# A three-layer graph network on one core: z1 transposed in VectorE blocks and by DMA through DRAM, source scores spread by DMA, the mix two units ahead, g1 and beta1 folded into W1 and b1

## The chip, the core and the metric

The kernel runs on 1 of the 8 cores of one Trainium2 chip. The core has TensorE (PE, matrix products into PSUM), VectorE (DVE), ScalarE (ACT), GpSimd (POOL), and SyncE (SP), which here issues most DMAs. Each engine runs its own instructions in order; semaphores tie them together. SBUF and PSUM have 128 partitions; ScalarE, VectorE and TensorE reach PSUM, DRAM is reached by DMA alone. The metric is device time in microseconds (us), a median of several executions.

## The reference

There are 64 graphs of 128 nodes with 256 features. Three layers follow one another, and a residual norm closes:

```python
mask = adj + eye > 0
for l in range(3):
    si = x @ attn_w[l, :d];  sj = x @ attn_w[l, d:]
    scores = si[:, :, None] + sj[:, None, :] + attn_b[l]
    scores = where(scores >= 0, scores, 0.2 * scores)
    attn = softmax(where(mask, scores, -inf), axis=-1)
    h = layernorm(x + attn @ x, g1[l], beta1[l])
    ff = gelu(h @ W1[l] + b1[l]) @ W2[l] + b2[l]        # 256 -> 1024 -> 256
    x = layernorm(h + ff, g2[l], beta2[l])
return plain_layernorm(x_input + x)
```

All of it is fp32.

## The kernel before

X, all 64 graphs, stays in SBUF for the whole run. A unit is 4 graphs of one layer (512 tokens), so there are 3 x 16 = 48 units, numbered u or t. Matrix products are split into a rounded high part and a low part, and three products (high-high, high-low, low-high) are added in PSUM: `x_hi`/`x_lo`, `pt_hi`/`pt_lo`, `ht_hi`/`ht_lo`, `act_hi`/`act_lo`, and the weights `w1_hi`/`w1_lo`, `w2_hi`/`w2_lo`.

One unit takes this way. VectorE takes the dot products of X with the two attention vectors (`token_dots`, L717), which gives source scores `neg_sj` and target scores `neg_si`, both one column per graph. TensorE spreads the source scores along the rows by four transposes (`spread_scores`, L980). `compare` (L735) turns the adjacency into 0 or 1, and GpSimd's `offsets` (L427) makes of it `neg_si` plus a large number where there is no edge. VectorE adds the two (`masked_scores`, L745), takes the leaky minimum and the row minimum (`leaky_minimum`, L750 and L753); ScalarE takes the exponentials (`softmax_numerators`, L583), which needs a change of its function table; TensorE transposes the probabilities (`transpose_probs`, L989), ScalarE and VectorE split them (`pt_high` L592, `pt_low` L771), and X is split beside (`x_high` L574, `x_low` L765). `mix_neighbours` (L970) is the product with X, `add_mix` (L782) scales it by the inverse row sums and adds X. Layer norm 1 follows: `statistics1` (L792), `aggregate1` (L800), four small GpSimd instructions (`scales1`, L464 to L469), and `normalise1` on ScalarE (L597), which gives z1. TensorE transposes z1 by eight transposes (`transpose_z`, L1011), ScalarE multiplies by g1, adds beta1 and rounds (`h_high`, L617 and L623), VectorE takes the low part (`h_low`, L813). Then the MLP: `first_product` (L1029, L1033) in 8 chunks c of 128 hidden units, each with gelu and rounding on ScalarE (`gelu`, L630, L633) and the low part on VectorE (`act_low`, L821), through three PSUM banks `ps_hid`, so that chunk c waits for the low part of chunk c-3; `second_product` (L1050 to L1055) graph by graph, the first graph following the low parts of all 8 chunks. GpSimd makes the residual q = z1 g1 + beta1 + b2 in two passes (L505, L512). `add_mlp` (L831) adds, layer norm 2 follows (`statistics2`, `aggregate2`, `scales2`, `normalise2` L597), and GpSimd multiplies X by g2 and adds beta2 (`scale_x` L285, `shift_x` L290).

The order is written by hand. Step t runs the MLP of unit t on all engines; beside it stand the mix and the norm 1 of unit t+1, the scores of unit t+2, the dots of unit t+3 and the norm 2 of unit t-1. Each engine's list of a step is the function `step` in its block, and `run_steps` calls it 48 times and some more, mostly in loops. In steps 1 to 8 and 17 to 24 GpSimd also splits a piece of the next layer's weights (`split_piece`). From step 34 on the last layer's units also get the closing norm (`add_input` L863, `statistics3`, `aggregate3`, `normalise3` on GpSimd L485), and SP loads the input again and stores the output.

SP's queue per step before: the adjacency of unit t+3 (L309), weight pieces, in the last layer an input load and an output store.

## Time and profile before

| | |
|---|---|
| time, median of 3 (lowest to highest) | 1297.09 us (1296.25 to 1297.32) |
| the profiled execution: its own time, its span | 1296.4 us, 1294.6 us |
| busy PE, ACT, DVE, POOL | 1241.7, 1068.2, 1011.7, 841.1 us |
| mean granted TensorE clock | 0.988 of full speed |
| DMA | 64.25 MB, 50 GB/s on the mean |

The span runs from the first instruction to the last of the profiled execution. Busy times of different engines overlap, so they don't add up. The chain of waits is followed back from the last instruction, and tells which engine set the end. A windows view gives the busy time of each engine in a stretch: where one is as long as the stretch, that engine never waited. In a timeline the second column is an instruction's duration; two VectorE instructions in a row overlap by some 0.1 us, since the next begins while the last drains. A duration far above its form's usual one is a wait inside the instruction.

### The profile page before, as it was taken

The page shows a single profiled execution, that of the slowest core. Times are in us where ns is not written, and L with a number is a line of the kernel's source. Part 1 is how long each engine was busy: PE and PEld are TensorE (multiplying, and loading weights), DVE is VectorE, ACT ScalarE, POOL GpSimd, SP SyncE. Part 2 cuts the span into 40 slices and gives each one's busy share as a digit, 9 for nine tenths or more (in the row PEclk, how much of TensorE's full clock was granted, in tenths as well). Part 3 has the DMA queues.
Part 4 walks back from the last instruction along what each step waited for, and adds up shares of the span by engine and source line. Part 5 has one row for each costly group of instructions (what it writes and reads, how often), then busy time and mean ns, then how long its engine had stood idle before and what let it go on. Part 6 is the DMA issues. An engine that isn't in the chain of part 4 may idle for free.

```text
span 1294.6 us, 28014 instructions
## 1 busy us (share of the span) xinstructions
PE 1241.7 (96%) x8256; PEld 1135.8 (88%) x8256; DVE 1011.7 (78%) x2794; ACT 1068.2 (83%) x1917; POOL 841.1 (65%) x940
## 2 busy tenths in 40 slices
PE   1799999999999999999999999999999999999993
PEld 1799999999989998999899989998999999999983
DVE  5677877787777777877877777778898899889766
ACT  1788888888888888888888888888888888888871
POOL 3547666766566556666675656565677777777766
PEclk9799999999999999999999999999999999999997
DMA  8800100010000231100100000030111111111111
GB/s 230 278 26 25 49 25 25 27 31 9 8 8 16 74 139 40 35 24 26 41 32 9 8 16 8 9 132 24 41 42 41 65 57 41 41 65 57 50 49 65
DMA packets 69814, 64.25 MB, mean 50 GB/s; under 512 B 7169, under 2 KB 60161, under 8 KB 69761
## 3 DMA queue, kind: packets, MB, share of 16 engines
q1 hardware_dynamic: 63008, 59.52, 14.1%
q10 hardware_dynamic: 6752, 4.08, 1.1%
q8 instruction: 26, 0.43, 0.1%
q14 instruction: 28, 0.22, 0.1%
HBM read 46.81 MB, written 16.78 MB: 49 GB/s over the span
## 4 chain that ended last, share of the span: by engine, by line
PE 95%; ACTq 1%; POOL 1%; DVE 1%; ACT 1%; issue 0%; DMA 0%; POOLq 0%; DVEq 0%; SPq 0%
PE ps_hid L1029 28%; PE ps_mlp L1055 14%; PE ps_mlp L1050 14%; PE ps_mlp L1051 14%; PE ps_hid L1033 14%; PE ps_mix L970 5%; PE ps_mix L1011 3%; PE ps_scores L989 2%; PE ps_scores L980 2%; ACTq L644 1%; POOL w_raw L485 0%; POOL scratch L467 0%; DMA out_dram<-w_raw 0%; DVE stats L792 0%; DVE dot_junk L717 0%
## 5 line engine op out<-in xcount | busy, mean ns | idle before, releaser
L1050 PE MATMUL ps_mlp<-w_hi,act_hi 128*128 128x256 f32 x1536 | 384.2, 289 | 0.0
L1051 PE MATMUL ps_mlp<-w_lo,act_hi 128*128 128x256 f32 x1536 | 372.4, 281 | 0.0
L821 DVE TENSOR_TENSOR act_lo<-ps_hid,act_hi 128x512 fp32r<-128x512 f32 x384 | 258.2, 683 | 139.8 <-ACT act_hi L633 136.2
L630 ACT ACTIVATE ps_hid<-ps_hid,b_cols 128x512 f32<-128x512 f32 x384 | 254.2, 662 | 114.7 <-PE ps_hid L1033 88.2
L1051 PEld LDWEIGHTS ps_mlp<-w_lo,act_hi 128*128 128x128 f32 x1536 | 289.6, 189 | 0.1
L1050 PEld LDWEIGHTS ps_mlp<-w_hi,act_hi 128*128 128x128 f32 x1536 | 289.2, 188 | 0.1
L1029 PE MATMUL ps_hid<-ht_hi,w_hi 128*128 128x512 f32 x768 | 241.9, 396 | 1.9 <-ACT ht_hi L623 1.9
L1029 PE MATMUL ps_hid<-ht_hi,w_lo 128*128 128x512 f32 x768 | 242.0, 396 | 0.0
L1033 PE MATMUL ps_hid<-ht_lo,w_hi 128*128 128x512 f32 x768 | 240.4, 394 | 0.0
L633 ACT ACTIVATE act_hi<-ps_hid 128x512 fp32r<-128x512 f32 x384 | 230.2, 600 | 12.1
L285 POOL TENSOR_TENSOR X<-X,g_rows 128x1024 f32 (+1 forms) x46 | 110.6, 2404 | 193.9 <-ACT X L597 193.9
L1055 PE MATMUL ps_mlp<-w_hi,act_lo 128*128 128x256 f32 x1536 | 213.9, 282 | 0.0
L1055 PEld LDWEIGHTS ps_mlp<-w_hi,act_lo 128*128 128x128 f32 x1536 | 195.6, 188 | 0.0
L1033 PEld LDWEIGHTS ps_hid<-ht_lo,w_hi 128*128 128x128 f32 x768 | 145.2, 189 | 34.3
L1029 PEld LDWEIGHTS ps_hid<-ht_hi,w_lo 128*128 128x128 f32 x768 | 145.3, 189 | 34.0
L1029 PEld LDWEIGHTS ps_hid<-ht_hi,w_hi 128*128 128x128 f32 x768 | 138.7, 189 | 27.2 <-issue 2.2
L467 POOL TENSOR_TENSOR scratch<-scratch,minus_half 128x4 f32<-128x4 f32 x112 | 147.1, 1314 | 9.3
L427 POOL TENSOR_SCALAR offset<-offset,neg_si 128x128 f32<-128x128 f32 x192 | 71.9, 375 | 124.6 <-DVE offset L735 110.9
L792 DVE BATCH_NORM_STATS2 stats<-res 128x6 f32<-128x256 f32 x384 | 133.9, 410 | 0.0
L505 POOL TENSOR_TENSOR q<-z,g_rows 128x1024 f32<-128x1024 f32 x48 | 115.5, 2407 | 10.4 <-DVE res L831 10.4
L512 POOL TENSOR_TENSOR q<-q,c_rows 128x1024 f32<-128x1024 f32 x48 | 118.3, 2464 | 0.0
L290 POOL TENSOR_TENSOR X<-X,beta_rows 128x1024 f32 (+1 forms) x46 | 110.5, 2403 | 7.7 <-POOL X L285 6.9
(71 smaller groups left out, 2000.8 us busy)
## 6 DMA issues: line engine op xcount, KB each, us to landing
adj_in<-in_adj_dram SPq DMA_DIRECT2D x47, 256.0 KB, 2.8
w_raw<-in_x_dram SPq DMA_DIRECT2D x15, 512.0 KB, 3.4
out_dram<-w_raw SPq DMA_DIRECT2D x15, 512.0 KB, 3.3
X<-in_x_dram SPq DMA_DIRECT2D x1, 6144.0 KB, 24.9
w_raw<-in_L_gnn_W_dram SPq DMA_DIRECT2D x4, 1024.0 KB, 11.8
w_parts<-piece_hi SPq DMA_DIRECT2D x16, 256.0 KB, 2.1
w_parts<-w_raw SPq DMA_DIRECT2D x16, 256.0 KB, 2.1
w_raw<-in_L_gnn_W_dram ACTq DMA_DIRECT2D x2, 1024.0 KB, 10.1
```

The lines of the kernel that those rows point to most:

```text
L467: pool.tensor_tensor(rstd, var, minus_half[:, :], ALU.pow).then_inc(norm_step, 1)
L505: pool.tensor_tensor(by_graph(q[:, :]), by_graph(z1[:, :]), rows4(g1_rows, u), ALU.mult).then_inc(q_step, 1)
L512: pool.tensor_tensor(by_graph(q[:, :]), by_graph(q[:, :]), rows4(c1_rows, u), ALU.add).then_inc(q_step, 1)
L630: act.activation(ps_hid[c % 3][:, :], ps_hid[c % 3][:, :], ACT.Gelu, bias=col(b1_cols, u, c)).then_inc(gelu_done, 1)
L633: act.activation(act_hi[:, c, :], ps_hid[c % 3][:, :], ACT.Copy).then_inc(act_hi_done, 1)
L792: dve.bn_stats(stats[:, b, :], src(b)).then_inc(stats_done, 1)
L821: dve.tensor_tensor(act_lo[:, c, :], ps_hid[c % 3][:, :], act_hi[:, c, :].bitcast(F32), ALU.subtract).then_inc(act_lo_done, 1)
L1029: pe.matmul(dst, w[:, k, cols], ht_hi[:, k, :], start=(n + k == 0), stop=False)
L1033: last = pe.matmul(dst, w1_hi[:, k, cols], ht_lo[:, k, :], start=False, stop=(k == KD - 1))
L1050: pe.matmul(dst, act_hi[:, c, tok], w2_hi[:, c, :], start=(c == 0), stop=False)
L1051: pe.matmul(dst, act_hi[:, c, tok], w2_lo[:, c, :], start=False, stop=False)
L1055: last = pe.matmul(dst, act_lo[:, c, tok], w2_hi[:, c, :], start=False, stop=(c == KF - 1))
```

## The change

Six things change together.

- **z1's transposes leave TensorE** (but for unit 0). VectorE transposes z1 in 32 x 32 blocks (`z_blocks`), SP stores the result to DRAM (`store_z`, 512 KB) and loads it back in four quarters with the blocks in their places (`load_z`), ScalarE rounds it (`z_high`), VectorE takes the low part (`z_low`).
- **The source scores are spread by DMA** (but for unit 0): SP stores `neg_sj` to DRAM element by element (512 pieces of 4 bytes) and loads it back to all partitions (`spread_sj`, `sj_rows`, 256 KB). `masked_scores` now reads `sj_rows` in SBUF in place of PSUM.
- **The inverse row sums and the residual go into the probabilities**: `walk` makes prob/rowsum + identity before the transpose, so `add_mix` goes, and statistics and `normalise1` read the mix in PSUM.
- **g1 and beta1 are folded**: W1's rows are scaled by g1 before the split (`scale_w1`), beta1 W1 is added to b1 at the start by 48 narrow matmuls (`fold_beta1`), so ScalarE's affine pass of `h_high` goes.
- **Everything in front of the MLP moves one unit ahead**: step t now has the mix of unit t+2, the scores of t+3, the dots of t+4, and the mix stands behind all eight chunks in place of between the second and the third. The residual is written over X one step ahead (`residual(t + 1)`), no longer to q.
- **Orders within a step change** on all engines, as the pieces below show.

The diff, cut to what moves the work of a step:

```diff
...
+            def spread_sj(u):
+                sp.wait_ge(dots_done, 2 * G * u + 2 * G)
+                sp.dma_start(sj_parts.rearrange("b i -> i b"), neg_sj[:, :]).then_inc(sj_stored, 16)
+                sp.wait_ge(sj_stored, 16 * u)
+                sp.wait_ge(neg_scores_done, u)
+                sp.dma_start(sj_rows[:, :], sj_parts.rearrange("(o b) i -> o (b i)", o=1).broadcast_to([P, T])
+                             ).then_inc(sj_in, 16)
+                hold(sp, sj_in, 16 * u)
...
+            def store_z(u):
+                sp.wait_ge(z1_blocks_done, u)
+                sp.dma_start(z_parts, z1_blocks[:, :]).then_inc(z1_stored, 16)
+            def load_z(u):
+                sp.wait_ge(z1_stored, 16 * u)
+                sp.wait_ge(zt_lo_done, u)
+                quarters = z_parts.rearrange("(a s) (c n) -> c s a n", a=C, c=C)
+                for c in range(C):
+                    sp.dma_start(zt_raw[c * Q:(c + 1) * Q, :, :, :].rearrange("p a n r -> p a (n r)"),
+                                 quarters[c]).then_inc(zt_in, 16)
+                hold(sp, zt_in, 16 * C * u)
...
-                    hold(sp, adj_landed, 16 * t + 48)
+                    load_adj(t + 4)
...
+                    store_piece(*piece)
                 if last_of is not None:
-                    load_parts(last_of + 1)
+                    load_w1_half(last_of + 1, 0)
+                    load_w1_half(last_of + 1, 1)
+                if mix:
+                    store_z(t + 2)
+                    load_z(t + 2)
+                if dots:
+                    hold(sp, adj_landed, 16 * t + 64)
+                    spread_sj(t + 4)
+                if last_of is not None:
+                    load_w2(last_of + 1)
...
+            def residual(u):
...
+                hold(pool, z1_done, G * u + G)
+                pool.tensor_tensor(by_graph(xg(u)), by_graph(z1[:, :]), rows4(g1_rows, u), ALU.mult
                                    ).then_inc(q_step, 1)
...
                 hold(pool, q_step, 2 * u + 1)
-                pool.tensor_tensor(by_graph(q[:, :]), by_graph(q[:, :]), rows4(c1_rows, u), ALU.add
+                pool.tensor_tensor(by_graph(xg(u)), by_graph(xg(u)), rows4(c1_rows, u), ALU.add
                                    ).then_inc(q_step, 1)
...
+                if close:
+                    scales2(t - 1)
+                if scores:
+                    offsets(t + 3)
+                if ahead:
+                    residual(t + 1)
                 if piece is not None:
                     split_piece(*piece)
-                if scores:
-                    offsets(t + 2)
-                if mix:
-                    scales1(t + 1)
...
-                if close:
-                    scales2(t - 1)
-                if mlp:
-                    shift_residual(t)
                 if out:
                     normalise3(t - 2)
+                if mix:
+                    scales1(t + 2)
...
-            def h_high(u):
...
+            def z_high(u):
...
+                                   ps_mlp[:, :, :].rearrange("p i (n a r) -> p (i n) a r", n=G, a=C), ACT.Copy
+                                   ).then_inc(zt_hi_done, 1)
+                else:
+                    hold(act, zt_in, 16 * C * u)
+                    act.wait_ge(hid_mm, KF * u)
+                    act.activation(zt_hi[:, :, :, :], zt_raw[:, :, :, :], ACT.Copy).then_inc(zt_hi_done, 1)
...
-                    x_high(t + 2)
-                if mix:
-                    normalise1(t + 1)
-                if scores:
-                    softmax_numerators(t + 2)
-                if mix:
-                    h_high(t + 1)
-                if scores:
-                    pt_high(t + 2)
+                    softmax_numerators(t + 3)
+                    x_high(t + 3)
+                if ahead:
+                    z_high(t + 1)
                 if close and update:
                     normalise2(t - 1)
                 if mix:
+                    normalise1(t + 2)
+                if scores:
+                    pt_high(t + 3)
+                if ahead:
...
+                    dve.wait_ge(sj_in, 16 * u)
...
+                dve.tensor_tensor(neg_scores[:, :], ps_scores[:, :] if first else sj_rows[:, :], offset[:, :], ALU.add
+                                  ).then_inc(neg_scores_done, 1)
...
+            def walk(u):
                 dve.wait_ge(prob_done, G * u + G)
-                need(dve, res1_done, G * u)
+                need(dve, walk_done, G * u)
                 dve.reciprocal(row_inv[:, :], row_sum[:, :]).then_inc(row_inv_done, 1)
+                dve.wait_ge(row_inv_done, u + 1)
+                for b in range(G):
+                    tok = slice(b * N, (b + 1) * N)
+                    dve.scalar_tensor_tensor(prob[:, tok], prob[:, tok], row_inv[:, b:b + 1], ident[:, :], ALU.mult,
+                                             ALU.add).then_inc(walk_done, 1)
...
-            def add_mix(u, i):
...
+            def z_blocks(u):
+                dve.wait_ge(z1_done, G * u + G)
+                need(dve, z1_stored, 16 * (u - 1))
+                dve.transpose(z1_blocks[:, :].rearrange("p (c n r) -> p c n r", c=C, n=G * KD),
+                              z1[:, :].rearrange("p (n c s) -> p c n s", n=G * KD, c=C)).then_inc(z1_blocks_done, 1)
...
+                    dve.tensor_tensor(zt_lo[:, :, :, :], zt_raw[:, :, :, :],
+                                      zt_hi[:, :, :, :].bitcast(F32), ALU.subtract).then_inc(zt_lo_done, 1)
...
-                    dve.tensor_tensor(res2[:, i * T:(i + 1) * T], ps_mlp[:, i, :], q[:, i * T:(i + 1) * T], ALU.add
-                                      ).then_inc(res2_done, 1)
+                    dve.tensor_tensor(res2[:, i * T:(i + 1) * T], ps_mlp[:, i, :],
+                                      X[:, bass.ds(group(u) * GD + i * T, T)], ALU.add).then_inc(res2_done, 1)
...
                 if close:
                     add_mlp(t - 1)
                 low(0)
...
+                if close:
                     statistics2(t - 1)
                 low(1)
...
                 if close:
                     aggregate2(t - 1)
+                low(2)
+                if scores:
+                    compare(t + 3)
+                low(3)
...
+                low(4)
+                if scores:
+                    masked_scores(t + 3)
+                low(5)
+                if scores:
+                    leaky_minimum(t + 3)
+                low(6)
...
+                low(7)
                 if mix:
...
+                    statistics1(t + 2)
+                    aggregate1(t + 2)
                 if out:
                     add_input(t - 2)
...
+                    statistics3(t - 2)
+                    aggregate3(t - 2)
                 if scores:
...
+                    walk(t + 3)
+                if ahead:
+                    z_low(t + 1)
+                if scores:
+                    x_low(t + 3)
                 if before_last:
                     scale_x(dve, t - 1)
                     shift_x(dve, t - 1)
+                if dots:
+                    token_dots(t + 4, 0)
+                if mix:
+                    z_blocks(t + 2)
                 if scores:
...
+                    pt_low(t + 3)
                 if dots:
...
+                    token_dots(t + 4, 1)
...
-            def spread_scores(u):
...
-            def transpose_z(u):
...
-                    mix_neighbours(t + 1)
-                if mlp:
-                    for c in range(2, KF):
-                        first_product(t, c, first_of)
-                if scores:
-                    spread_scores(t + 2)
+                    mix_neighbours(t + 2)
                 if mlp:
                     second_product(t, 0, first_of)
                     second_product(t, 1)
-                if mix:
-                    transpose_z(t + 1)
+                if scores:
+                    transpose_probs(t + 3)
                 if mlp:
                     second_product(t, 2)
-                if scores:
-                    transpose_probs(t + 2)
...
```

On VectorE, and beside it on GpSimd, around the masked scores of a straight step (step 1; the loops have the same order). VectorE before, names as above:

```order
L821 TENSOR_TENSOR act_lo<-ps_hid,act_hi 128x512 [waits act_hi_done] x3
L745 TENSOR_TENSOR neg_scores<-ps_scores,offset 128x512 [waits prob_done,offset_done,scores_mm]
L765 TENSOR_TENSOR x_lo<-X,x_hi 128x1024 [waits mix_mm,x_hi_done]
L750 SCALAR_TENSOR_TENSOR neg_scores<-neg_scores 128x512 [waits neg_scores_done]
L753 TENSOR_REDUCE neg_max<-neg_scores 128x4 [waits leaky_done]
```

VectorE after, where L836 is `masked_scores`, L842 and L845 `leaky_minimum`, and L924 `act_low`:

```order
L924 TENSOR_TENSOR act_lo<-ps_hid,act_hi 128x512 [waits act_hi_done] x2
L836 TENSOR_TENSOR neg_scores<-sj_rows,offset 128x512 [waits prob_done,offset_done,sj_in]
L924 TENSOR_TENSOR act_lo<-ps_hid,act_hi 128x512 [waits act_hi_done]
L842 SCALAR_TENSOR_TENSOR neg_scores<-neg_scores 128x512 [waits neg_scores_done]
L845 TENSOR_REDUCE neg_max<-neg_scores 128x4 [waits leaky_done]
L924 TENSOR_TENSOR act_lo<-ps_hid,act_hi 128x512 [waits act_hi_done] x2
```

GpSimd after, where L541 ends `scales2`, L486 is `offsets`, L577 and L580 are `residual`, L524 and L526 a weight piece:

```order
L541 TENSOR_TENSOR scratch<-scratch 128x4 [waits norm2_step]
L486 TENSOR_SCALAR offset<-offset,neg_si 128x128 [waits neg_si_done,blocked_done]
L486 TENSOR_SCALAR offset<-offset,neg_si 128x128 x3
L577 TENSOR_TENSOR X<-z,g_rows 128x1024 [waits z1_done,c1_done]
L580 TENSOR_TENSOR X<-X,c_rows 128x1024 [waits q_step]
L524 CAST piece_hi<-w_raw 128x512 [waits w1_scaled]
L526 TENSOR_TENSOR w_raw<-w_raw,piece_hi 128x512 [waits piece_hi_done]
```

The masked scores moved from behind the last low part to between the fifth and the sixth, and wait for `sj_in` in place of TensorE; `residual` follows right behind `offsets`, where the two passes of q had stood apart.

On VectorE at the end of a step, before:

```order
L753 TENSOR_REDUCE neg_max<-neg_scores 128x4 [waits leaky_done]
L759 RECIPROCAL row_inv<-row_sum 128x4 [waits res1_done,prob_done]
L717 SCALAR_TENSOR_TENSOR dot_junk,si_raw<-X,wi_rows 128x256 [waits scores_mm,dots_done,neg_si_done,x_in_rest]
L717 SCALAR_TENSOR_TENSOR dot_junk,si_raw<-X,wi_rows 128x256 [waits dots_done] x3
L717 SCALAR_TENSOR_TENSOR dot_junk,neg_sj<-X,wj_rows 128x256 [waits dots_done] x4
L722 TENSOR_SCALAR neg_si<-si_raw,bias_attn 128x4 [waits offset_done,dots_done]
L813 TENSOR_TENSOR ht_lo<-ps_mix,ht_hi 128x1024 [waits hid_mm,ht_hi_done]
L771 TENSOR_TENSOR pt_lo<-ps_scores,pt_hi 128x512 [waits mix_mm,pt_hi_done]
```

And after, where L851 and L855 are `walk`, L910 `z_low`, L862 `x_low`, L802 the dots, L899 `z_blocks`, L868 `pt_low`:

```order
L851 RECIPROCAL row_inv<-row_sum 128x4 [waits walk_done,prob_done]
L855 SCALAR_TENSOR_TENSOR prob<-prob,row_inv,ident 128x128 [waits row_inv_done]
L855 SCALAR_TENSOR_TENSOR prob<-prob,row_inv,ident 128x128 x3
L910 TENSOR_TENSOR zt_lo<-zt_raw,zt_hi 128x1024 [waits zt_hi_done]
L862 TENSOR_TENSOR x_lo<-X,x_hi 128x1024 [waits mix_mm,x_hi_done]
L802 SCALAR_TENSOR_TENSOR dot_junk,si_raw<-X,wi_rows 128x256 [waits dots_done,neg_si_done,x_in_rest]
L802 SCALAR_TENSOR_TENSOR dot_junk,si_raw<-X,wi_rows 128x256 [waits dots_done] x3
L899 STREAM_TRANSPOSE z_blocks<-z 128x1024 [waits z1_stored,z1_done]
L868 TENSOR_TENSOR pt_lo<-ps_scores,pt_hi 128x512 [waits mix_mm,pt_hi_done]
L802 SCALAR_TENSOR_TENSOR dot_junk,neg_sj<-X,wj_rows 128x256 [waits dots_done,sj_stored]
L802 SCALAR_TENSOR_TENSOR dot_junk,neg_sj<-X,wj_rows 128x256 [waits dots_done] x3
L809 TENSOR_SCALAR neg_si<-si_raw,bias_attn 128x4 [waits offset_done,dots_done]
```

The block transpose now stands between the two halves of the dots, behind `walk`, `z_low` and `x_low`.

On SP in the first steps, before (L320 and L321 are raw weights, L309 the adjacency, L328 and L331 a weight piece):

```order
L321 DMA w_raw<-in_L_gnn_W_dram 128x8x256
L309 DMA adj_in<-in_adj_dram 128x4x128 [waits blocked_done]
L328 DMA w_parts<-piece_hi 128x512 [waits piece_hi_done,adj_landed]
L331 DMA w_parts<-w_raw 128x512 [waits piece_lo_done]
L309 DMA adj_in<-in_adj_dram 128x4x128 [waits blocked_done]
```

And after, step 1 in full (L320 is the adjacency, L339 and L342 the piece, L374 `store_z`, L382 `load_z`, L364 and L367 `spread_sj`):

```order
L320 DMA adj_in<-in_adj_dram 128x4x128 [waits blocked_done,sj_in]
L339 DMA w_parts<-piece_hi 128x512 [waits piece_hi_done]
L342 DMA w_parts<-w_raw 128x512 [waits piece_lo_done]
L374 DMA z_parts<-z_blocks 128x1024 [waits z1_blocks_done]
L382 DMA zt_raw<-z_parts 32x4x256 [waits zt_lo_done,z1_stored]
L382 DMA zt_raw<-z_parts 32x4x256 x3
L364 DMA sj_parts<-neg_sj 128x4x1 [waits dots_done,adj_landed,zt_in]
L367 DMA sj_rows<-sj_parts 128x512 [waits neg_scores_done,sj_stored]
```

Each of SP's new DMAs waits for the one in front of it, and the spread for the landed quarters of z.

## Rows read from the trace of the kernel before

**Rows 1.** The page: busy us by engine, and the chain that ended last.

```profile
PE 1241.7 (96%) x8256; PEld 1135.8 (88%) x8256; DVE 1011.7 (78%) x2794; ACT 1068.2 (83%) x1917; POOL 841.1 (65%) x940
...
PE 95%; ACTq 1%; POOL 1%; DVE 1%; ACT 1%; issue 0%; DMA 0%; POOLq 0%; DVEq 0%; SPq 0%
```

**Rows 2.** Windows: length, busy PE, PEld, DVE, ACT, POOL, granted clock, DMA.

```profile
41.80:43.50 1.70, 1.70 (x4) 1.41 (x5) 1.70 (x4) 1.67 (x3) 1.70 (x2) 0.50 1.10 348
610.60:636.30 25.70, 25.70 (x173) 23.57 (x172) 19.94 (x56) 22.32 (x41) 17.08 (x19) 1.00 0.09 31
```

**Rows 3.** TensorE's timeline, one middle unit: start, duration in us, line.

```profile
602.67 1.04 PE L1011 MATMUL ps_mix<-ident,z 128*128 128x128 f32 x8
603.46 0.36 PE L1050 MATMUL ps_mlp<-w_hi,act_hi 128*128 128x256 f32 x1
...
606.39 0.60 PE L989 MATMUL ps_scores<-ident,prob 128*128 128x128 f32 x4
606.74 0.36 PE L1050 MATMUL ps_mlp<-w_hi,act_hi 128*128 128x256 f32 x1
...
622.25 0.60 PE L980 MATMUL ps_scores<-ident,neg_sj 128*128 128x128 f32 x4
622.60 0.36 PE L1050 MATMUL ps_mlp<-w_hi,act_hi 128*128 128x256 f32 x1
```

**Rows 4.** Timelines of VectorE and GpSimd, instructions that stand side by side.

```profile
58.24 2.40 POOL L512 TENSOR_TENSOR q<-q,c_rows 128x1024 f32<-128x1024 f32 x1
...
59.14 2.60 DVE L765 TENSOR_TENSOR x_lo<-X,x_hi 128x1024 fp32r<-128x1024 f32 x1
...
43.14 2.39 POOL L505 TENSOR_TENSOR q<-z,g_rows 128x1024 f32<-128x1024 f32 x1
...
43.49 2.31 DVE L717 SCALAR_TENSOR_TENSOR dot_junk<-X,wi_rows 128x256 f32<-128x256 f32 x1
...
1121.84 0.47 POOL L469 TENSOR_TENSOR scratch<-scratch 128x4 f32<-128x4 f32 x1
```

**Rows 5.** Groups of VectorE by form: busy us, mean ns of one, idle before.

```profile
L821 DVE TENSOR_TENSOR act_lo<-ps_hid,act_hi 128x512 fp32r<-128x512 f32 x384 | 258.2, 683 | 139.8 <-ACT act_hi L633 136.2
...
L792 DVE BATCH_NORM_STATS2 stats<-res 128x6 f32<-128x256 f32 x384 | 133.9, 410 | 0.0
...
L765 DVE TENSOR_TENSOR x_lo<-X,x_hi 128x1024 fp32r<-128x1024 f32 x48 | 70.3, 1464 | 2.1 <-ACT x_hi L574 2.1
...
L717 DVE SCALAR_TENSOR_TENSOR dot_junk<-X,wi_rows 128x256 f32<-128x256 f32 x144 | 54.8, 433 | 10.4 <-DMA bias_attn<-in_L_gnn_attn_b_dram 7.4 <-issue 1.8
```

**Rows 6.** The same view, ScalarE.

```profile
L597 ACT ACTIVATE z<-res,scratch 128x256 f32<-128x256 f32 x192 | 99.5, 592 | 6.4 <-POOL scratch L469 6.4
...
L583 ACT ACTIVATE prob<-neg_scores,neg_max 128x128 f32<-128x128 f32 x192 | 74.8, 391 | 1.5 <-DVE neg_max L753 1.0
...
L583 ACT ACT_TABLE_LOAD x46 | 59.0, 1283 | 0.8
...
L574 ACT ACTIVATE x_hi<-X 128x1024 fp32r x36 | 37.9, 1052 | 0.0
```

**Rows 7.** The same view, GpSimd.

```profile
L467 POOL TENSOR_TENSOR scratch<-scratch,minus_half 128x4 f32<-128x4 f32 x112 | 147.1, 1314 | 9.3
...
L505 POOL TENSOR_TENSOR q<-z,g_rows 128x1024 f32<-128x1024 f32 x48 | 115.5, 2407 | 10.4 <-DVE res L831 10.4
...
L427 POOL TENSOR_SCALAR offset<-offset,neg_si 128x128 f32<-128x128 f32 x192 | 71.9, 375 | 124.6 <-DVE offset L735 110.9
...
L485 POOL TENSOR_SCALAR w_raw<-w_raw,scratch 128x256 f32<-128x256 f32 x60 | 33.3, 570 | 2.7 <-POOL scratch L469 2.2
```

**Rows 8.** DMA issues: engine, count, KB each, median us from issue to landing.

```profile
adj_in<-in_adj_dram SPq DMA_DIRECT2D x47, 256.0 KB, 2.8
...
out_dram<-w_raw SPq DMA_DIRECT2D x15, 512.0 KB, 3.3
...
g_cols<-in_L_gnn_g_dram ACTq DMA_DIRECT2D x2, 1.5 KB, 4.7
```

389 lines of the change are left out of this document (221 added, 168 removed).

## The prediction

> **What bounds the kernel now.** I read the page first. TensorE is busy 1241.7 us of a span of 1294.6, and 95% of the chain that ended last is TensorE [rows 1]. Then windows of one unit in the middle: over 25.70 us TensorE is busy for 25.70, VectorE for 19.94, ScalarE for 22.32, GpSimd for 17.08 [rows 2]. So a middle step costs what TensorE's instructions cost, 25.7 us, and the other engines have 3.4 to 8.6 us of room each. The timeline of TensorE shows what the transposes take there [rows 3]. Last I looked for the places where VectorE and GpSimd hinder each other, since the change moves work on both [rows 4].
>
> **What is taken from TensorE.** From the start of the z1 transposes to the next matmul 0.79 us pass (602.67 to 603.46), and from the spread's to the next 0.35 (622.25 to 622.60); after each, the first matmul of another kind takes 0.36 in place of 0.28, some 0.08 more [rows 3]. That is 1.31 us a unit. The transposes of the probabilities (606.39 to 606.74) stay. 47 of 48 units are rid of the two: 62 us, 1235 in all, if TensorE stays the one that is waited for. A step would then take 24.4 us. ScalarE loses the affine pass, VectorE loses `add_mix` and gains `walk` and the block transpose, about even.
>
> **What it adds: a port that two engines share.** A VectorE instruction with two operands in SBUF stands still while GpSimd runs a long one. The split of X at 59.14 took 2.60 us: GpSimd's add ran from 58.24 to 60.64, and the split ended 1.10 behind that. A dot at 43.49 took 2.31, where its form has 0.43 [rows 5], and ended 0.27 behind GpSimd's 45.53 [rows 4]. A GpSimd instruction that comes upon VectorE's dots waits for one of them, not for all: 0.47 at 1121.84 [rows 4]. Before, the masked scores and the low part of z read PSUM and never met this. Now both read two SBUF operands, and so does `walk`. GpSimd's long passes are 2.4 us each, four a unit [rows 7], and their places change. `residual` follows directly behind `offsets`, whose end `masked_scores` waits for. GpSimd goes on at once, VectorE only by a semaphore, so GpSimd has the port for 2.4 us, and then again for the second pass. `scale_x` and `shift_x` now come when `normalise2` ends, in front of `normalise1`, and meet the dots.
>
> **What it adds: a relay.** `masked_scores(t+3)` in step t waits for a spread that SP issued in step t-1 behind the z transfers, and these waited for `z_blocks` of step t-1, which stands late in VectorE's list. So there is a loop, once a step: masked scores, VectorE's and ScalarE's list up to `z_blocks`, four DMA hops, masked scores. The hops by rows [rows 8]: storing z, 512 KB, 3.3 as the output store of that size. Loading it in four issues, 3.6: the 3.3 for the bytes and a little for three more issues (2.8 to 5.6, one and two loads of 256 KB). Storing 512 single elements, 4.2: 384 of them took 4.7 in the rush of the start, which would be 6.3 for 512, and the least is 2.8 as the adjacency. The spread load of 256 KB, 2.8 (up to 4.7). Together 13.9, with 11.2 and 19.9 as bounds.
>
> The Trainium skill (DMA: Bandwidth & Descriptors, Anatomy of one DMA) gives some 2.0 us and the bytes at 436 GB/s for a DMA, stated for another queue than SP's. By that the hops are an estimated 3.2, 3.2, 2.0 and 2.6, 11.0 in all, a step would take 32.1 in place of 33.0, and the total would be 30 us lower; no run here shows such a chain.
>
> **The timetable of a middle step**, with the start of `masked_scores` as 0. VectorE: masked scores, a low part, leaky minimum, row minimum, four instructions of 512 elements at 0.68, overlapping a little [rows 5]: 2.7. ScalarE from there: table 1.28, four exponentials with their sums 1.7, `x_high` and `z_high` 1.05 each, `normalise2` 2.1 (99.5 us over 192 is 0.52 for one) [rows 6]: it ends at 9.9, and `normalise1` at 12.0. VectorE meanwhile: two low parts 1.2, statistics and aggregation 1.8 (four at 0.41, overlapping), `walk` 1.5 (four of 128 elements, between 0.2 and the 0.43 of 256) to about 7.5; `z_low` waits for `z_high` at 7.8 and ends at 9.0, `x_low` at 10.2 (1.2 each, the 1.46 of the row without its waits). `scale_x` has been ready since 10.0 and takes the port till 12.6; one dot; `shift_x` till 15.35; three dots till 16.4; `z_blocks` 1.2, till 17.6. Nothing like that transpose is in the trace; 1.2 is a pass over 1024 elements with one operand, 0.6 and 2.4 are half and twice that, and the dots make `z_blocks` late anyway. With the hops, the next masked scores are due at 31.5.
>
> By then GpSimd has come round: VectorE's last dots end at 19.7, `add_mlp`, two low parts, `statistics2`, aggregation at 24.0; `scales2` takes some 2.1 (its longest part 1.31) and 0.4 behind `compare`, `offsets` 1.8 (four at 0.375 and the gaps), so `residual` runs from 28.2 to 30.6 and 30.8 to 33.2 [rows 7]. Masked scores due at 31.5 wait for 33.2, and by the rows above end there some 0.1 sooner than if they had started then: **33.0 us a step**, 7.3 over the 25.7. With hops of 11.2 they get the gap at 30.6, and then the leaky minimum stands behind the second pass: 32.1. With 19.9: 37.5. TensorE waits each step for the last low parts, which stand behind the masked scores.
>
> In the closing-norm steps VectorE takes 3.0 more (an add of 1.2, statistics and aggregation 1.8) in front of `walk`, and GpSimd's `normalise3`, 2.1 and four at 0.57 [rows 7], alternates with VectorE for the port and stands in front of `scales1`, so `normalise1` ends at about 19.4 and `z_blocks` at 20.7. With 13.9 that is 34.6, and the second pass of `residual` makes it about **36.5**, 10.8 over.
>
> **The rest.** Fold matmuls are 48 of one column and W1's scaling two GpSimd passes; both lie under loads at the start, 0 to 3 us, taken as 0. At the start units 1 and 2 each need a spread of 7.0 (4.2 and 2.8) where TensorE took 0.35, with VectorE's list behind it: 14 (0 to 20). At two layer changes W2's loads now queue behind the spread: up to 7.0 each, taken as 7 in all. The last four steps have no spread: 1.3 less each, 5. TensorE now reads z in runs of 32 columns; no row shows such a read, taken as 0.
>
> **The sum**, against the profiled execution's own 1296.4 (0.7 under the median, so the median stands the same): 33 middle steps (1 to 33) at 7.3 are 241; 10 steps (34 to 43) at 10.8 are 108; 14 + 7 - 5 are 16. 1296.4 + 365 = 1661, say **1660**.
>
> **The rivals.**
>
> 1. *TensorE stays the bound.* If GpSimd and VectorE don't meet and the hops end in time, 1296.4 - 62 + 0 to 14: about **1240**, faster. For it: the engines' busy times leave room [rows 2]. Against: `masked_scores` becomes ready by the same event that lets `residual` go, so they meet in any step that isn't later still.
> 2. *The relay without the collisions.* If the dots slip in front of `scale_x`, `z_blocks` waits only for `normalise1` at 12.0 and ends at 13.2; with 13.9 a step takes 27.0, if the residual is past too, and a closing step 32.2: 33 x 1.3 + 10 x 6.5 + 16 on top: **1420**; with hops of 11.2 some 1300. Slower as well, decided by who has the port at 10.2 in the timetable; a margin of 0.2 us is less than I can tell.
> 3. *The clock falls as well.* TensorE would now stand still some 8 us a step. At the start, with gaps between its bursts, its granted clock was 0.50 in the stretch 41.80 to 43.50, the lower of its levels, 1.2 GHz, and 1.00 in the steady stretch [rows 2]. The Trainium skill (TensorE: Matmul & The Clock Gate, Part 1) says that the clock is lowered after idling and raised after sustained work; the trace agrees at its start. With the second product at half rate, `add_mlp` comes 4 us later and all behind it: 33 x 11.7 + 10 x 15 + 16: **1850**; a part of that if only some steps fall.
> 4. *No change to be seen.* The loop at just 25.7 would take hops of 12.5 without collisions, and a start for free.
>
> **How the numbers follow.** The forecast, port and relay together, 0.50, with 1560 to 1740 its own range from the hops. Rival 2 0.27, nearly all slower; rival 1 0.11; rival 3 0.11; rival 4 0.01. A measurement of this kernel tells 0.2%, 2.6 us, from none. Faster 0.11 from rival 1 and 0.01 from the fastest corner of rival 2, 0.12; within 0.2% 0.01; slower 0.87. The range goes from 1380, which leaves out rival 1 and the fast quarter of rival 2, to 1800, inside rival 3: some 0.2 is left out.
>
> **What would show it.** Masked scores that last well over 0.7 or start only when the spread lands; dots and `x_low` of 2 to 3 us; TensorE's waits named by `act_lo`; SP's four hops 11 to 16 us from `z_blocks` to `sj_rows`; a step of 33. Wrong: TensorE busy through a whole middle step; masked scores of 0.7 starting as soon as `offsets` ends; hops under 8 us.

## The result, and the profile after

The changed kernel takes **1949.2 us** (median of 4, 1947.55 to 1950.13) where the kernel before takes 1296.99: a ratio of 1.503, 95% interval 1.500 to 1.506. Forecast were 1660 and a range of 1380 to 1800. The sign and the mechanism came out, the size did not. The profiled execution took 1948.55, its span 1946.8.

The page, busy us by engine and the chain that ended last; the counterpart of [rows 1]:

```profile
PE 1412.4 (73%) x7788; PEld 1225.5 (63%) x7788; DVE 1189.9 (61%) x2842; ACT 985.1 (51%) x1819; POOL 896.3 (46%) x946
...
DMA 48%; DVE 21%; issue 11%; ACT 6%; POOL 4%; SPq 3%; PE 3%; DVEq 1%; ACTq 1%; POOLq 0%
```

TensorE has fallen from 95% of the chain to 3%, and DMA, which was not in it, has 48%. Two engines alone tell little here: no engine is busy for more than 73%, so something goes round in a circle. One step in the middle, as in [rows 2] (length, busy PE, PEld, DVE, ACT, POOL, granted clock, DMA):

```profile
794.97:833.32 38.35, 28.55 (x160) 24.68 (x160) 24.83 (x57) 20.69 (x38) 17.85 (x18) 0.86 0.18 55
```

From the masked scores of one step to those of the next it is 38.35 us. Over 28 steps the mean, taken from one issue of z's store to the next, is 38.36, and in the closing-norm steps 42.77. VectorE's timeline of that step (start, duration, line; in brackets the idle time before and what ended it), with lines left out between:

```profile
794.97 0.69 DVE L836 TENSOR_TENSOR neg_scores<-sj_rows,offset 128x512 f32<-128x512 f32 x1 [11.30 <-DMA sj_rows<-sj_parts]
...
800.93 1.14 DVE L855 SCALAR_TENSOR_TENSOR prob<-prob,row_inv,ident 128x128 f32<-128x128 f32 x4
...
804.90 2.65 DVE L802 SCALAR_TENSOR_TENSOR dot_junk<-X,wi_rows 128x256 f32<-128x256 f32 x1
...
807.48 2.66 DVE L802 SCALAR_TENSOR_TENSOR dot_junk<-X,wi_rows 128x256 f32<-128x256 f32 x1
...
810.07 0.41 DVE L802 SCALAR_TENSOR_TENSOR dot_junk<-X,wi_rows 128x256 f32<-128x256 f32 x1
...
810.76 1.23 DVE L899 STREAM_TRANSPOSE z_blocks<-z 128x1024 f32<-128x1024 f32 x1
...
833.32 0.69 DVE L836 TENSOR_TENSOR neg_scores<-sj_rows,offset 128x512 f32<-128x512 f32 x1 [11.36 <-DMA sj_rows<-sj_parts]
```

GpSimd beside it, the same columns:

```profile
804.87 2.40 POOL L296 TENSOR_TENSOR X<-X,g_rows 128x1024 f32 x1 [0.97 <-ACT X L670]
807.47 2.39 POOL L301 TENSOR_TENSOR X<-X,beta_rows 128x1024 f32 x1 [0.19 <-POOL X L296]
...
823.09 2.39 POOL L577 TENSOR_TENSOR X<-z,g_rows 128x1024 f32 x1
825.67 2.40 POOL L580 TENSOR_TENSOR X<-X,c_rows 128x1024 f32 x1 [0.19 <-POOL X L577]
```

GpSimd takes `scale_x` at 804.87, 0.03 us ahead of the first dot, and that dot lasts 2.65 in place of 0.41; `shift_x` starts 0.01 ahead of the second, which lasts 2.66. The block transpose itself is 1.23 and ends at 811.99, 17.0 us behind the start of the masked scores. VectorE then has some more work, until 821.96, and stands for 11.36 us until the spread lands. What lies between is the relay, in the chain of waits (start, us, what):

```profile
812.02 2.61 DMA z_parts<-z_blocks
...
815.97 2.87 DMA zt_raw<-z_parts
...
819.20 8.81 DMA sj_parts<-neg_sj
...
828.03 5.09 DMA sj_rows<-sj_parts
...
833.32 0.07 DVE neg_scores L836
```

and in the DMA issues (count, KB, median us to landing), which answer to [rows 8]:

```profile
z_parts<-z_blocks SPq DMA_DIRECT2D x47, 512.0 KB, 2.6
zt_raw<-z_parts SPq DMA_DIRECT2D x188, 128.0 KB, 2.8
...
sj_rows<-sj_parts SPq DMA_DIRECT2D x47, 256.0 KB, 5.0
```

From 812.02 to 833.32 it is 21.3 us, against 13.9 forecast. The store of 512 single elements alone takes 8.81; over units 5 to 34 its mean is 9.7.

TensorE stands still in each step, and its clock falls behind that. Its timeline:

```profile
796.31 0.58 PE L1175 MATMUL ps_mlp<-w_hi,act_lo 128*128 128x256 f32 x1 [6.53 <-DVE act_lo L924]
...
799.21 0.41 PE L1170 MATMUL ps_mlp<-w_hi,act_hi 128*128 128x256 f32 x1
```

Windows of the same stretch (columns as above):

```profile
784.00:789.00 5.00, 5.00 (x36) 4.61 (x36) 0.00 (x0) 2.89 (x5) 4.63 (x4) 1.00 0.00 0
796.30:804.30 8.00, 6.63 (x30) 6.05 (x31) 7.16 (x19) 6.55 (x15) 2.79 (x4) 0.54 0.28 97
805.00:811.00 6.00, 6.00 (x49) 5.85 (x48) 6.00 (x9) 3.34 (x7) 4.67 (x2) 1.00 0.01 3
```

The granted clock is 1.00 before the wait of 6.53 us, 0.54 in the 8 us behind it, near the lower level of 1.2 GHz, and 1.00 again after that. Behind each of the 40 waits of more than 3 us in this trace it is 0.50 to 0.67 over the 8 us that follow. That is the third rival's mechanism; here it costs next to nothing, because VectorE and the relay don't wait for those matmuls: no TensorE work stands in the chain of this step, and 3% of the whole chain is TensorE's.

At the start, TensorE's first MLP product stands at 64.31, where it worked in the stretch from 41.80 on before [rows 2]:

```profile
24.55 6.99 PE L1125 MATMUL ps_hid<-beta_cols,w_raw 128*128 128x1 f32 x32 [13.01 <-DMA b_cols<-in_L_gnn_b_dram]
...
36.63 13.65 PE L1125 MATMUL ps_hid<-beta_cols,X 128*128 128x1 f32 x64
...
63.54 1.11 PE L1097 MATMUL ps_scores<-ident,prob 128*128 128x128 f32 x4 [11.18 <-DVE prob L855]
64.31 1.20 PE L1149 MATMUL ps_hid<-zt_hi,w_hi 128*128 128x512 f32 x2
```

The 48 fold matmuls show as 96 passes, 20.6 us on TensorE. I had them at 0. Only the first block is on the path: it waits 13.01 for its load and takes 6.99, and so holds the transposes of unit 0's probabilities, ready at 20.05, back to 31.39. Behind the second block TensorE waits 11.18 more for unit 1's `walk`, and that waits for unit 1's spread, whose store alone takes 12.81 from 37.47 on.

**Where the miss of 289 us lies**, by the forecast's own steps: 33 middle steps of 38.36 in place of 33.0 are 177; 10 closing steps of 42.77 in place of 36.5 are 63; the rest, which is the start, the layer changes and the last steps, is 255 (1949.2 - 33 x 38.36 - 10 x 42.77) where before it is 192 (1297 - 43 x 25.7), 63 more in place of 16 more, so 49 (with the roundings).

### The profile page after: what moved, and what is told of

It is laid out like the page before. It is cut to its first block, busy times and chain, and to the rows that moved or that the text cites. A ratio compares the mean times of both kernels' runs of the same rounds, so it can differ in the third digit from the quotient of the medians.

```text
span 1946.8 us, 27277 instructions
## 1 busy us (share of the span) xinstructions
PE 1412.4 (73%) x7788; PEld 1225.5 (63%) x7788; DVE 1189.9 (61%) x2842; ACT 985.1 (51%) x1819; POOL 896.3 (46%) x946
## 4 chain that ended last, share of the span: by engine, by line
DMA 48%; DVE 21%; issue 11%; ACT 6%; POOL 4%; SPq 3%; PE 3%; DVEq 1%; ACTq 1%; POOLq 0%
DMA sj_parts<-neg_sj 23%; DMA sj_rows<-sj_parts 11%; DMA zt_raw<-z_parts 7%; DMA z_parts<-z_blocks 6%; DVE dot_junk L802 6%; SPq L382 3%; DVE z_blocks L899 3%; DVE act_lo L924 3%; DVE stats L878 2%; DVE x_lo L862 2%; ACT L656 2%; POOL w_raw L557 2%; POOL scratch L539 1%; DVE neg_scores L842 1%; ACT zt_hi L699 1%
## 5 line engine op out<-in xcount | busy, mean ns | idle before, releaser
L1175 PE MATMUL ps_mlp<-w_hi,act_lo 128*128 128x256 f32 x1536 | 286.1, 318 | 307.4 <-DVE act_lo L924 306.7
L1171 PE MATMUL ps_mlp<-w_lo,act_hi 128*128 128x256 f32 x1536 | 436.1, 313 | 0.0
L1149 PE MATMUL ps_hid<-zt_hi,w_hi 128*128 128x512 f32 x768 | 268.7, 433 | 112.7 <-DVE act_lo L924 109.0
L836 DVE TENSOR_TENSOR neg_scores<-sj_rows,offset 128x512 f32<-128x512 f32 x47 | 34.4, 732 | 490.1 <-DMA sj_rows<-sj_parts 490.1
L924 DVE TENSOR_TENSOR act_lo<-ps_hid,act_hi 128x512 fp32r<-128x512 f32 x384 | 258.1, 682 | 85.3 <-ACT act_hi L711 85.2
L1149 PE MATMUL ps_hid<-zt_hi,w_lo 128*128 128x512 f32 x768 | 257.0, 418 | 0.0
L1153 PE MATMUL ps_hid<-zt_lo,w_hi 128*128 128x512 f32 x768 | 255.4, 415 | 0.0
L1149 PEld LDWEIGHTS ps_hid<-zt_hi,w_hi 128*128 128x128 f32 x768 | 145.3, 202 | 174.5 <-DVE act_lo L924 141.2
L802 DVE SCALAR_TENSOR_TENSOR dot_junk<-X,wi_rows 128x256 f32<-128x256 f32 (+1 forms) x192 | 218.9, 1193 | 6.6 <-DMA bias_attn<-in_L_gnn_attn_b_dram 6.6
L1149 PEld LDWEIGHTS ps_hid<-zt_hi,w_lo 128*128 128x128 f32 x768 | 153.7, 200 | 41.1
L1153 PEld LDWEIGHTS ps_hid<-zt_lo,w_hi 128*128 128x128 f32 x768 | 152.1, 198 | 40.8
L670 ACT ACTIVATE z<-ps_mix,scratch 128x256 f32<-128x256 f32 x192 | 92.4, 561 | 113.2 <-POOL scratch L541 113.2
L296 POOL TENSOR_TENSOR X<-X,g_rows 128x1024 f32 (+1 forms) x46 | 115.9, 2519 | 26.5 <-ACT X L670 26.1
```

The source lines that it names most:

```text
L296: eng.tensor_tensor(by_graph(xg(u)), by_graph(xg(u)), rows4(g2_rows, u), ALU.mult).then_inc(x_step, 1)
L802: dve.scalar_tensor_tensor(dot_junk[:, n % 2, :], xb(u, b), -1.0, row(weights, u), ALU.mult, ALU.mult, accum_out=dot[:, b:b + 1]).then_inc ...
L924: dve.tensor_tensor(act_lo[:, c, :], ps_hid[c % 3][:, :], act_hi[:, c, :].bitcast(F32), ALU.subtract).then_inc(act_lo_done, 1)
L1149: pe.matmul(dst, w[:, k, cols], moving(zt_hi, k), start=(n + k == 0), stop=False)
L1153: last = pe.matmul(dst, w1_hi[:, k, cols], moving(zt_lo, k), start=False, stop=(k == KD - 1))
L1171: pe.matmul(dst, act_hi[:, c, tok], w2_lo[:, c, :], start=False, stop=False)
```

## The experiments

Three questions: is it the relay or the port that costs the 12.7 us a step, which hop is dear and why, and would TensorE's saving be there at all without both. Step times are means over units 5 to 33 (middle) and 36 to 45 (closing), from one issue of z's store to the next. Diffs are cut to their core.

### The spread back on TensorE

```diff
-                    spread_sj(t + 4)
...
+                        if scores and c == (5 if head else 2):
+                            spread_scores(t + 3)
...
-                dve.tensor_tensor(neg_scores[:, :], ps_scores[:, :] if first else sj_rows[:, :], offset[:, :], ALU.add
+                dve.tensor_tensor(neg_scores[:, :], ps_scores[:, :], offset[:, :], ALU.add
```

> The changed kernel with the source scores spread by TensorE again, behind the third chunk of the first product; z still goes through DRAM. Theory, that the step is set by a loop through four serial DMA hops (store z 2.6, load z 4.3, store source scores 8.9, spread load 5.1 us, with 17.2 us of the engines' lists between): without the last two the loop closes only through z, from z_high over z_blocks (10.4 us) and 6.9 us of hops, 17.3 a step, so TensorE is the bound again at 24.4 + 0.43 = 24.8 us a step; total 1297 - 47 x 0.87 = 1256, up to 1276 with what the start has grown by. Rival, that VectorE and GpSimd standing in each other's way holds the step: masked scores then wait behind both passes of the residual and the steps stay at 28 to 31 us, 1380 to 1520.

1521.71 us, ratio 1.176 [1.174, 1.178]; a step takes 28.98, a closing step 34.24. So 9.4 us a step, three quarters of the loss, go with the source scores' relay (z still goes through DRAM), but the kernel doesn't come back to TensorE's bound. VectorE's timeline, two instructions of one step:

```profile
719.27 0.69 DVE L826 TENSOR_TENSOR neg_scores<-ps_scores,offset 128x512 f32<-128x512 f32 x1 [0.29 <-POOL offset L482]
...
720.47 1.78 DVE L832 SCALAR_TENSOR_TENSOR neg_scores<-neg_scores 128x512 f32<-128x512 f32 x1
```

and GpSimd's:

```profile
719.31 2.39 POOL L573 TENSOR_TENSOR X<-z,g_rows 128x1024 f32 x1
```

The masked scores read PSUM here and take 0.69 under `residual`'s first pass; the leaky minimum, with two operands in SBUF, lasts until 0.55 behind the pass's end at 721.70. Residual and scores do meet as soon as the scores don't come late. What is left is a second ring: masked scores, exponentials, the two long dots, `z_blocks`, the second half of the dots, layer norm 2, `offsets`, masked scores; the chain of waits goes through it in this order. The rival is right in the step; the total lies 1.7 us above its range. Its mechanism is right in part: it had the masked scores wait for both passes, and they don't; the leaky minimum behind them does.

### The spread's store in 16-byte pieces

```diff
-        sj_parts = nc.dram_tensor("sj_parts", [G, N], F32, kind="Internal").ap()
+        sj_parts = nc.dram_tensor("sj_parts", [N, G], F32, kind="Internal").ap()
...
-                sp.dma_start(sj_parts.rearrange("b i -> i b"), neg_sj[:, :]).then_inc(sj_stored, 16)
+                sp.dma_start(sj_parts, neg_sj[:, :]).then_inc(sj_stored, 16)
```

The order of graphs is mended where VectorE reads `sj_rows`, with a stride.

> The changed kernel with the source scores stored as they lie, 128 pieces of 16 bytes in place of 512 of 4, and read with a stride by the masked scores. If the 8.9 us of this hop are a price by the piece, it falls to about 3 us (the store of z, 128 pieces of 4 KB, takes 2.6), a middle step from 38.4 to 32.5, and the total by 44 x 5.9 to about 1690. If the 8.9 us are a price of a small store to DRAM whatever its pieces, nothing changes: 1949 within 15.

1667.03 us, ratio 1.287 [1.285, 1.290]; steps of 32.09 and 37.34. The relay's chain and the issues:

```profile
822.81 1.40 DMA sj_parts<-neg_sj
824.22 4.07 DMA sj_rows<-sj_parts
...
830.52 2.17 DVE neg_scores L843
```

```profile
sj_parts<-neg_sj SPq DMA_DIRECT2D x47, 2.0 KB, 1.4
```

The same 2 KB land in 1.40 us as 128 pieces of 16 bytes, in 8.81 as 512 pieces of 4. The edit changes the number of the pieces and their size together, so which of the two makes the price isn't told apart (some 11 ns a piece here, 17 there). The theory's 32.5 and 1690 came close, and the hop is shorter than its 3 us. The step falls by 6.3, with some 0.4 lost again by the masked scores' strided read. The four hops now take 12.6 (z's store starts at 815.67, the spread has landed at 828.29), and the step is near what I had forecast, 33.0 for hops of 13.9 and 32.1 for 11.2: the scores now come upon `residual`, and the leaky minimum takes 2.17. So the one mis-sized hop carries the miss in the middle steps.

### z's load beside the spread's store

```diff
                     store_z(t + 2)
-                    load_z(t + 2)
                 if dots:
                     spread_sj(t + 4)
+                if mix:
+                    load_z(t + 2)
+                if dots:
+                    load_sj(t + 4)
```

> The changed kernel with SP's order turned: the store of the source scores is issued right behind the store of z, when the dots are done, and not when the quarters of z have landed; loads in the order z, source scores. If the serial order of the hops is what costs, the store starts 5.0 us sooner, a middle step is 33.4 and the total 1949 - 44 x 5.0 = 1729. If transfers of one queue take turns, the 512 KB of the quarters and the 512 pieces hinder each other, and less than 2 us a step is won: above 1860.

1865.28 us, ratio 1.441 [1.438, 1.443]; 36.34 and 41.53. Putting the two hops side by side gains 2.0 us a step of the 5.0 expected. SP's issues, then the chain:

```profile
813.59 0.38 SPq L364 DMA_DIRECT2D sj_parts<-neg_sj  x1
814.25 1.74 SPq L384 DMA_DIRECT2D zt_raw<-z_parts  x4
```

```profile
815.56 11.78 DMA zt_raw<-z_parts
...
827.55 3.25 DMA sj_rows<-sj_parts
```

The quarters of z land 11.78 us behind their last issue, where it was 2.87: they stand behind the 512 pieces, which SP issued 0.66 us earlier. The Trainium skill (DMA: Bandwidth & Descriptors, Queues, rings and completion order) says that one engine's DMAs use one ring on each of the DMA engines, and that a ring's descriptors are consumed in order; the trace agrees, at the price of 8.9 us. The rival is right: the total is above 1860, and the gain just its limit of 2 us.

### The block transpose ahead of the dots

```diff
-                if dots:
-                    token_dots(t + 4, 0)
                 if mix:
                     z_blocks(t + 2)
+                if dots:
+                    token_dots(t + 4, 0)
```

> The changed kernel with the block transpose of z1 ahead of the first four dots on VectorE, nothing else. Two of these dots take 2.65 us each since GpSimd scales X beside them; if that wait is part of the loop, the block transpose starts when z1 is done, 4.0 us sooner, and a middle step is 34.4; in the closing steps it waits for z1 already (5.7 us at 1508 to 1514), so nothing is won there: 1949 - 33 x 4.0 = 1817. If VectorE's list is not in the loop: 1949. If the transpose itself stands still beside GpSimd: between the two.

1771.1 us, ratio 1.368 [1.365, 1.371]; 33.61 (4.75 less) and 40.82 (1.95 less, where I had expected none). VectorE's list up to `z_blocks` is in the loop. Four dots with 5.9 us, some 4.5 of them (2 x 2.24) waits for GpSimd's passes, no longer stand in front of `z_blocks`; that now waits 1.52 for z1 instead, and one dot is still held up, for 2.46 in all. The theory's 34.4 and 1817 were a little too high, and why the closing steps gain isn't shown.

### The first dots early, spread on TensorE

To the first experiment's kernel:

```diff
                 low(3)
+                if dots:
+                    token_dots(t + 4, 0)
```

(and out of their place ahead of `z_blocks`).

> As the kernel with the spread on TensorE (1521.7 us, 29.0 a middle step, 34.2 a closing one), and the first four dots of the unit ahead moved on VectorE from the end of the step to behind the fourth low part, a place where GpSimd has only short instructions. Theory, that without the source scores' relay the step is set by a ring through VectorE's list and GpSimd's (dots, add_mlp, statistics, scales2, offsets, masked scores, table, exponentials, x_low, dots), in which two dots of 2.65 us standing still beside the scaling of X are the largest part that can go: the ring falls by some 4.9 to 24.1, under TensorE's 24.8, which is the bound then; middle steps 24.8 to 25.5, total 1521.7 - 33 x 3.7 = 1400, and to 1310 if the closing steps gain the 9 us as well. Rival, that the wait only moves to the next VectorE instruction with two operands beside the scaling or the residual: steps stay within 1 us of 29.0, 1490 to 1520.

1434.06 us, ratio 1.107 [1.105, 1.109]; 26.38 and 33.79. 2.6 us a step come from the place of the first four dots, under `scale_x` and `shift_x`. Neither expectation holds: 24.8 to 25.5 wasn't reached, the rival's 29.0 is left well behind, and closing steps hardly gained.

### All dots early, the spread by DMA

To the kernel with 16-byte pieces: both halves of the dots behind the fourth and fifth low part, `neg_si` behind the masked scores, and on SP

```diff
                     load_adj(t + 4)
+                    hold(sp, adj_landed, 16 * t + 64)
+                    spread_sj(t + 4)
```

> The changed kernel with its source scores still spread by DMA (stored in pieces of 16 bytes), but all eight dots of the unit ahead moved to the middle of the step, behind the fourth and the fifth low part, and the spread ahead of z in SP's list. Theory, that the relay costs because it stands behind z_blocks and is wanted before it, not because it takes long: now its two hops (1.4 and 4.1 us) start some 15 us sooner and end long before the next masked scores, and z's two hops have a step's time of slack; the ring through VectorE and GpSimd falls to some 24 us as well, so TensorE is the bound at 24.4 a step: 20 us under the run with the spread on TensorE. Rival, that DMA hops cost however early they are issued: middle steps of 28 or more, above 1450.

1607.05 us, ratio 1.241 [1.238, 1.243]; 30.70 and 35.25. The relay is off the path, the spread's load being issued at 744.59, a step before it is read. Yet the step is 4.3 longer than in the fifth experiment, with the spread on TensorE (where the second half of the dots stood elsewhere too). VectorE's timeline:

```profile
742.72 1.09 DVE L836 TENSOR_TENSOR neg_scores<-sj_rows,offset 128x512 f32<-128x512 f32 x1 [0.19 <-POOL offset L484]
743.73 2.31 DVE L809 TENSOR_SCALAR neg_si<-si_raw,bias_attn 128x4 f32<-128x4 f32 x1
...
746.55 2.55 DVE L843 SCALAR_TENSOR_TENSOR neg_scores<-neg_scores 128x512 f32<-128x512 f32 x1
```

GpSimd's, and TensorE's:

```profile
742.76 3.25 POOL L575 TENSOR_TENSOR X<-z,g_rows 128x1024 f32 x1
746.20 2.35 POOL L578 TENSOR_TENSOR X<-X,c_rows 128x1024 f32 x1 [0.19 <-POOL X L575]
```

```profile
750.47 0.39 PE L1178 MATMUL ps_mlp<-w_hi,act_lo 128*128 128x256 f32 x1 [3.41 <-DVE act_lo L925]
```

This is the collision that the forecast had drawn: `residual` right behind `offsets`, VectorE's scores beneath both passes. The masked scores get ahead of the first pass by 0.04 us (1.09 is the length of their read with a stride, see the last experiment), and the pass lasts 3.25, not 2.39, presumably for it; then `neg_si`, four elements a partition, takes 2.31, and the leaky minimum ends 0.55 behind the second pass. The last low parts queue behind, TensorE waits 3.41, its granted clock is 0.77 over the 7.5 us that follow, and here TensorE is waited for: its second product is 41% of the chain from 725 to 760. The rival's numbers fit (28 or more, above 1450), but not its cause, since the spread has landed long before it is read. The Trainium skill (SBUF — State Buffer, Who interferes with whom) says that VectorE and GpSimd share one pair of ports, which the first to issue holds for its whole instruction, while a VectorE instruction with one operand in SBUF, outside certain modes that `tensor_scalar` can enter, stays out of it; the traces agree: 0.69 for the masked scores from PSUM under a pass, 1.78 to 2.65 for those with two operands, 2.31 for that `tensor_scalar`.

### The residual behind the leaky minimum

Two kernels, one on the fifth's (spread on TensorE, second half of the dots early as well), one on the sixth's (by DMA):

```diff
+                if scores:
+                    hold(pool, leaky_done, t + 4)
                 if ahead:
                     residual(t + 1)
...
-                if out:
-                    normalise3(t - 2)
                 if mix:
                     scales1(t + 2)
+                if out:
+                    normalise3(t - 2)
```

and `walk` ahead of the closing add on VectorE.

> As the kernel with the spread on TensorE and early dots (1434.1 us, 26.4 a middle step, 33.8 a closing one), with three more moves: all eight dots in the middle of the step, GpSimd's residual held back until the leaky minimum is done, and in the closing steps norm 1's scales ahead of the closing norm on GpSimd and the walk ahead of the closing add on VectorE. Theory, that what is left over TensorE's 24.8 is VectorE standing still beside GpSimd's long passes (1.1 us of the leaky minimum, 1.5 of a dot) and, in the closing steps, norm 1 queued behind the closing norm (6.3 us at z_blocks): middle steps 24.8 to 25.1, closing steps 25 to 27, total 1434 - 33 x 1.45 - 11 x 7.5 = 1304, that is 1285 to 1320. Rival, that the ring has another floor near 26 (the residual held back only pushes GpSimd's later work): 1380 to 1430.

> The changed kernel with source scores spread by DMA in pieces of 16 bytes and early dots (1607.1 us, 30.7 a middle step, 35.2 a closing one), with the residual held back until the leaky minimum is done and the closing steps in the other order. Theory, that the 30.7 are not the relay's but those of the masked scores (0.4), the small neg_si (2.1) and the leaky minimum (1.9) standing still beside the residual, by which TensorE waits 3.4 us and then runs at a lower clock: with the residual held back the step falls to TensorE's 24.4, and the total to some 20 us under the kernel with the spread on TensorE, 1265 to 1300. Rival, that the relay itself costs: above 1400.

With the spread on TensorE 1399.61 us, ratio 1.081 [1.079, 1.082], 27.28 and 27.97; by DMA 1420.53, 1.098 [1.096, 1.099], 27.43 and 28.37. The closing steps lose 5.8 and 6.9 us. Two moves were made there together; for the closing norm in front of `scales1` speaks the changed kernel's chain of waits, where it stands for 3.9 us (1505.97 to 1509.83) while `z_blocks` waits 5.66 for z. The middle steps disappoint, since the passes (723.96 to 728.94) and the weight piece behind them now meet `walk`. VectorE and TensorE of the first of the two:

```profile
727.52 3.72 DVE L849 SCALAR_TENSOR_TENSOR prob<-prob,row_inv,ident 128x128 f32<-128x128 f32 x4
```

```profile
731.29 0.65 PE L1101 MATMUL ps_scores<-ident,prob 128*128 128x128 f32 x4 [2.39 <-DVE prob L849]
```

`walk` takes 3.72 where it took 1.14, and TensorE waits 2.39 for it. The port's price moved; it didn't go. With the spread on TensorE the total is in the rival's range; the closing steps fell as the theory has it, but not to its 25 to 27. By DMA the total is above the rival's 1400 as well, but its cause, the relay, isn't shown: the middle step is only 0.15 longer than with the spread on TensorE.

### The 4-byte store where nothing waits for it

The kernel by DMA just shown, with the second experiment's edit undone.

> The same again with the source scores stored in 512 pieces of 4 bytes, as the changed kernel does. Theory, that the place of the relay in the step decides and not its length: its two hops, 14 us, start at the dots in the middle of the step and are wanted a step later, so the total is that of the kernel with 16 bytes within 10 us. Rival, that the long store still sets the step, since SP's list is serial (14 for the spread, 7 for z, the waits between): 29 or more a step, above 1430.

1460.24 us, ratio 1.129 [1.127, 1.132]; 27.74 and 29.60. In the middle the slow store, 8.9 us on the mean against 1.7, costs 0.3 a step on the mean, and that lies at the layer change, where TensorE waits for W2 behind it (steps of 32.66 and 30.52, before 26.03 and 26.65). The steady steps are 0.4 shorter, 26.27 against 26.65, since the masked scores are no longer read with a stride (0.69 against 1.09). So off the loop the store costs a steady step nothing. I expected 10 us in all and got 40: some 21 at the start, where units 1 and 2 wait for it (the first z store is at 124.8 in place of 103.9), and 1.2 in each closing step. Of the rival the total came true (above 1430), the step of 29 didn't.

### A later transpose and a leaner start

The seventh and eighth with the probabilities' transposes behind the third graph of the second product, and at the start the fold matmuls and W1's scaling behind what the first MLP waits for.

```diff
                     second_product(t, 1)
+                    second_product(t, 2)
                 if scores:
                     transpose_probs(t + 3)
                 if mlp:
-                    second_product(t, 2)
                     second_product(t, 3)
```

> As the kernel with the spread on TensorE and the residual held back (1399.6 us; 27.3 a middle step, 28.0 a closing one), with TensorE's transposes of the probabilities behind the third graph of the second product in place of the second, and at the start the fold matmuls (7.0 and 13.7 us on TensorE) behind the first mix and the first transposes and the scaling of W1 behind the first norm. Theory, that TensorE waits 2.4 us a step (1.3 in closing steps) for the walk, which now stands still beside the residual (3.7 us in place of 1.1), and that its own list is 25.1: eight chunks at 1.43, 3 hundredths more than before since z is read in runs of 32 columns, and 13.7 for the rest: middle steps 25.1 to 25.4, closing steps 26.5, the first product some 12 us sooner: 1400 - 33 x 2.0 - 11 x 1.4 - 12 = 1306. It is not to beat the kernel before by more than 1%: 1285 to 1325. Rival, that GpSimd's work is pushed on once more: middle steps stay above 26.5, 1370 or more.

> The same moves made in the kernel with the source scores spread by DMA in pieces of 16 bytes (1420.5 us). Theory: TensorE's list is 0.43 us a unit shorter, 24.7, and nothing waits for the relay, so 15 to 20 us under the kernel with the spread on TensorE, less what the relays of units 1 and 2 cost at the start (some 10 us): 1285 to 1315. Rival, that z's relay and the source scores' one behind each other in SP's list hold TensorE: the step stays at 27 and more, 1390 or more.

1365.29 us, ratio 1.054 [1.052, 1.055], 26.22 and 27.93; by DMA 1394.06, 1.077 [1.076, 1.079], 26.45 and 28.31. Both missed their range: 0.9 us a step remain over what TensorE's work turns out to take (25.32, below), and the start gained nothing, the first z store being at 91.5 in place of 91.7, because `compare(2)` on VectorE waited 12.5 us there for its adjacency, and with the spread on TensorE the `walk` from 56.16 on took 9.51 beside GpSimd's split of W1. By DMA the first z store is at 108.9 in place of 103.9. The rivals' totals are near (1370 or more, 1390 or more), their steps of 26.5 and 27 or more weren't reached.

### The residual split in two

The kernel with the spread on TensorE just shown, `residual`'s second pass behind `scales1`, weight pieces last, `compare(2)` later at the start; SP's store of a weight piece and the order of GpSimd's start are moved with it:

```diff
                     residual(t + 1)
-                if piece is not None:
-                    split_piece(*piece)
                 if mix:
                     scales1(t + 2)
+                if ahead:
+                    residual(t + 1, 1)
```

> As the last kernel with the spread on TensorE (1365.3 us; 26.2 a middle step on the mean, 27.3 in steps with a weight piece, 27.9 a closing one), with GpSimd's list turned: norm 1's scales between the two passes of the residual, weight pieces last in the step, and at the start the compare of unit 2 (it waited 12.5 us for its adjacency) behind the work of unit 1. Theory, that the ring which still holds TensorE goes leaky minimum, both residual passes (4.9), piece (2.0), scales of norm 1 (3.8), normalise1, table, gelu: with one pass and the piece out of it, it falls by 2.4 to 4.4 us below TensorE's list of 25.1, so middle steps 25.2 to 25.5, closing ones 26 to 27, the start some 10 us shorter: 1365 - 33 x 0.9 - 11 x 1.4 - 10 = 1310, that is 1290 to 1325. Rival, that the second pass and the piece come back elsewhere (VectorE's low parts standing still beside them): 1345 to 1375.

1307.97 us, ratio 1.010 [1.008, 1.012]; 25.32 and 27.03. A window of 300 us (columns as above):

```profile
200.00:500.00 300.00, 300.00 (x1952) 269.14 (x1952) 242.13 (x655) 244.42 (x451) 219.06 (x194) 1.00 0.23 80
```

The theory's ranges hold, but for 0.03 in the closing step; the first z store is at 76.65 in place of 91.5. TensorE is busy without a gap: no wait for relay or port is left in the middle, and the step is 25.32 against 25.70 before. What keeps the whole over the kernel before: 33 middle steps give back 12.5 us, 10 closing steps cost 13.3, start and end some 10. So leaving z's transposes out is worth 0.38 where the forecast had 0.87 (0.79 and 0.08; the spread is still there). Of the 0.49 that lack, 0.4 go into the first product. TensorE here:

```profile
600.69 0.64 PE L1157 MATMUL ps_hid<-zt_hi,w_hi 128*128 128x512 f32 x2
...
602.13 0.64 PE L1157 MATMUL ps_hid<-zt_hi,w_hi 128*128 128x512 f32 x2
```

and in the kernel before:

```profile
613.88 0.63 PE L1029 MATMUL ps_hid<-ht_hi,w_hi 128*128 128x512 f32 x2
...
615.27 0.64 PE L1029 MATMUL ps_hid<-ht_hi,w_hi 128*128 128x512 f32 x2
```

One chunk of six matmuls takes 1.44 us in place of 1.39, 0.4 over 8 chunks. That the reads of z in runs of 32 columns are the cause is argued from the one thing that differs in these matmuls, not shown apart.

### The same with the spread by DMA

From unit 3 on the spread goes by DMA, 16-byte pieces, issued ahead of z; units 1 and 2 keep TensorE's. In the expectation, e12 is the kernel just shown, e10 and e11 the two of the section before it.

```diff
+                    hold(sp, adj_landed, 16 * t + 64)
+                    spread_sj(t + 4)
...
-                        if scores and c == (5 if head else 2):
-                            spread_scores(t + 3)
```

> As e12, but from unit 3 on the source scores are spread by DMA again (stored as they lie, 128 pieces of 16 bytes, issued on SP ahead of z), so TensorE's four spread transposes leave the steps; units 1 and 2 keep theirs at the start. In e12 TensorE was busy without a gap in the middle, at 25.32 us a step, spread included. Theory (what the change takes from TensorE is real and was only covered up by the loop): the step falls by the 0.43 us that the spread and the slow matmul behind it take in the kernel before, to 24.9, a closing step from 27.03 to 26.6 to 27.0; 33 x 0.43 = 14 and up to 10 x 0.43 = 4 under e12's 1308, so 1289 to 1295, TensorE busy through a middle window. Rival (the DMA spread costs elsewhere what it saves, as between e10 and e11, where it made a middle step 0.23 and a closing step 0.38 longer): 25.5 and 27.4, 1315 to 1322, with TensorE waiting for low parts or for the probabilities.

1321.91 us, ratio 1.021 [1.020, 1.022]; 25.15 and 27.44. Neither expectation holds by itself: a middle step gains 0.17 of the 0.43, a closing step loses 0.41, and the first z store stands at 87.9 in place of 76.7. The window:

```profile
200.00:500.00 300.00, 297.76 (x1900) 264.21 (x1899) 249.14 (x670) 246.95 (x455) 220.64 (x203) 1.00 0.29 91
```

TensorE's own list did shrink: 297.76 us over 11.93 steps are 24.96 a step, 0.36 less. But it now waits 2.24 us in the window, near 0.2 a step, which eats half of that. A VectorE group of the same stretch:

```profile
L840 DVE TENSOR_TENSOR neg_scores<-sj_rows,offset 128x512 f32<-128x512 f32 x12 | 13.1, 1094 | 1.8 <-POOL offset L482 1.8
```

The masked scores, read with a stride, take 1.09 in place of 0.68, at the place in the step where TensorE waits for the low parts. In total the DMA spread costs 13.9 us more here than the transposes that it replaces, and 11.3 of them stand at the start, where z's first store waits in SP's list behind the spreads of units 3 and 4 and an adjacency load between them (70.56 to 82.00); another order of SP's start wasn't tried. None of the variants beats the kernel before.

## Why the prediction was right in sign and wrong in size

- **TensorE no longer the bound** (rival 1 at 0.11): right. 3% of the chain is TensorE's.
- **The loop** (masked scores, VectorE and ScalarE up to `z_blocks`, four hops, masked scores): right, in the order in which it was drawn. The timetable to `z_blocks` gave 17.6 and 20.7 in a closing step; measured are 17.0 and 21.3 (1494.03 to 1515.31). A slip beside it: rival 2's step, 13.2 and 13.9, is 27.1 and not 27.0, which moves nothing else.
- **The dots under `scale_x` and `shift_x`**: right, each pass holds up one dot, 2.65 and 2.66.
- **The hops: here the forecast failed.** z's store took 2.6 (3.3), its load 4.2 from the first issue (3.6), the spread's store 8.8, and 9.7 on the mean (4.2, bounds 2.8 and 6.3), its load 5.1 (2.8, at most 4.7); with the gaps 21.3 in place of 13.9, outside the upper bound of 19.9 (the lower, 11.2, takes z's store at 2.8 and not at its 3.3). 17.0 and 21.3 are the step of 38.3. The step of the forecast that failed is the price of the store of 512 single elements, 4.2; next to it the spread's load, 2.3 short. I had the row that came nearest, 384 single elements in 4.7 [rows 8], scaled it to 6.3, and then discounted it for the rush of the start; 6.3 would still have been short. I overlooked two more rows of this form in that view (shown below this list): 384 elements in 6.2, which scales to 8.3, and 1024 in 12.2, which scales to 6.1. All three are loads into SBUF at the start, and this is a store to DRAM. The second and ninth experiments show that the pieces, their number and size together, make the price (1.4 against 8.8), and that it costs a steady step nothing off the loop.
- **The residual on the masked scores** (due at 31.5, waiting till 33.2): didn't happen in the changed kernel, since the spread landed after both passes (823.09 to 828.07 against 833.12). With the hops shortened to 12.6 it happens, and the step is 32.09, at the 32.1 that I had worked out for hops of 11.2 and below the 33.0 for 13.9.
- **The closing steps**: forecast 10.8 over 25.7, measured 17.1, by the same hops. The reason that I gave, the closing norm in front of `scales1`, is borne out by the chain of waits (3.9 us of it) and by the seventh and eighth experiments, where it was moved together with `walk`.
- **The clock** (rival 3): it falls behind each of the 40 waits of more than 3 us, as I had it, but I had priced it as if the second product were on the path. It isn't, while the relay is longer than everything else. In the sixth experiment it is (41% of a stretch of its chain).
- **The start**: +14, fold matmuls 0, layer changes +7: measured together with the end some +63. The fold matmuls aren't all under loads: of their 20.6 us on TensorE the first block's 6.99, with the load it waits for, holds unit 0 up; the second lies under the wait for unit 1's spread. TensorE's waits for W2 at the layer changes are hidden by the loop: the steps there take 36.6 to 38.7. The spreads of units 1 and 2 took 12.8 and 11.4 for the store alone (4.2 each).
- **z read in runs of 32 columns**: taken as 0. The first product takes some 0.4 us a unit more, and that these reads are the cause is not shown. That did not matter at 38 us a step; it is most of what halves the gain once TensorE is the bound.

The overlooked rows, from the DMA issues of the kernel before (count, KB, median us to landing):

```profile
b_cols<-in_L_gnn_b_dram ACTq DMA_DIRECT2D x3, 4.0 KB, 12.2
...
beta_cols<-in_L_gnn_beta_dram ACTq DMA_DIRECT2D x2, 1.5 KB, 6.2
```

The forecast of 1660 is in fact the kernel with 16-byte pieces, 1667.03. That is largely a coincidence: its middle steps are cheaper than I had them (32.09), its closing steps (37.34) and its start dearer, and the exchanged term is 1.4 where I had 4.2.

## What to carry to other kernels

When work leaves a saturated engine for DMA, ask first which ring of waits the transfer closes: a hop costs nothing beside the work and its whole length on a ring, and then also its neighbours in its queue. Price a transfer by the rows whose pieces are like its own, not by its bytes; look at all of them, and don't discount the dearest without a reason that a row shows. Here the rows gave 6.1 to 8.3, all short of the 8.8, and 8.3 would have been near. Where VectorE and GpSimd share the work, moving a long pass away from one victim gives it the next, until it stands beside instructions that read PSUM or a single operand.

## What the chip showed that I had not expected

- 512 pieces of 4 bytes take 8.8 us to DRAM (9.7 on the mean, 8.6 to 11.8), 128 pieces of 16 bytes 1.4, for the same 2 KB; and 512 KB issued behind the first on the same queue land in 11.8 in place of 2.9.
- The fold matmuls of one column, two passes each, cost 0.21 to 0.22 us a pass at the start (6.99 for 32, 13.65 for 64): as much as a 256-column pass at the lower clock, where they stand 0.21 apart (799.21 and on). The profile gives a granted clock of 1.00 for that start, which doesn't fit this pace, and why stays open. In the twelfth experiment 64 such passes took 13.65 at a granted clock of 0.50, and 32 took 3.98, 0.12 a pass, at 0.89, where 256-column passes at full speed stand 0.12 apart too (58.76 and on).
- VectorE's read of 512 elements with a stride of four took 1.09 in place of 0.68.
- VectorE's block transpose of 128 x 1024 fp32 takes 1.23 us, as long as a plain pass over as many elements (`x_lo`, 1.22), and ran its 1.23 also where GpSimd's passes stood beside it (at 737.18 in the seventh experiment 1.25, under `shift_x`).
